# Attention taken three images at a time, with split 16-bit projections and 128-row heads

### What does this kernel compute?

```python
# h: (128 images, 169 tokens, 128), float32
x = layernorm(h)
q = sigmoid(x @ Wq); k = sigmoid(x @ Wv); v = sigmoid(x @ Wk)
score = einsum('bqu,bku->bqk', q, k) / sqrt(128)
masked = where(triu(ones(169, 169)), -inf, score)   # a token sees only earlier tokens
attn = softmax(masked[:, 1:, :]), with a row of zeros for token 0
h = h + attn @ v
# router: logits = layernorm(h) @ Ws + bs; the expert is the argmax, its weight the largest probability
h = h + weight * expert(layernorm(h))
```

### What was edited?

The attention takes three images a step, in 43 steps. The head of an image is 127 rows, the three remainders of 42 rows share one tile of 126, and a step has four tiles. The projections (queries, keys, values) are no longer 32-bit matmuls: activations and weights are each split into a high and a low 16-bit part, ScalarE writes the high part and VectorE the low one, and three 16-bit matmuls (high by high, high by low, low by high) are summed. The "+ 1" on the queries goes from VectorE to ScalarE. The buffers of tanh and exp go from two to one, and the scores take two PSUM banks, the second shared with an output tile, so that part of the scores waits for the sums of the step before. A constant extra key makes the denominator never zero, so its max goes. Heads are handled as 128 rows, and the last one is sent outside the table by its index. Router batches are of up to five triples (20 tiles), and each is handled one step later. The embedding's write to hnT is in the new order.

```diff
-PAIRS = IMAGES // 2
-HEAD = 9 * GRID
+TRIPLES = -(-IMAGES // 3)
+HEAD = 127
 TAIL = TOKENS - HEAD
-PAIR = 2 * TOKENS
-
-BATCH = 4
-BATCHES = [(4 * b, 4) for b in range(14)] + [(56, 3), (59, 2), (61, 2), (63, 1)]
+TRIPLE = 3 * TOKENS
+TILES = 4
+
+X_H1, X_H0, X_T0 = 0, HEAD, 2 * HEAD
+X_H2 = X_T0 + 3 * TAIL
+BANK = 512
+
+BATCH = 5
+BATCH_SIZES = [2, 3, 5, 5, 5, 5, 5, 4, 3, 3, 2, 1]
+BATCHES = [(sum(BATCH_SIZES[:i]), n) for i, n in enumerate(BATCH_SIZES)]
+RING = 15
...
+        E_T, E_1 = 0, TAILS
+        E_0 = E_1 + HEAD
+        E_0T, E_Z0 = E_0 + HEAD, E_0 + TOKENS
+        E_1T = BANK
+        E_Z1 = E_1T + TAIL
+        E_2T = E_Z1 + 2 * TAIL
+        E_2 = E_2T + TAIL
+        E_COLS = E_2 + HEAD
+        TAIL_COLUMNS = [E_0T, E_1T - TAIL, E_Z1]
+        O_AT = 5 * BANK - (D + 1)
...
+                nc.scalar.activation(p_hi[:, :, :], kept.w_qkv[:, :, :], ACT.Copy, scale=W_SCALE).then_inc(s_phi, 1)
+
+                def x_high(p):
+                    if p >= 2:
+                        act.wait_ge(s_vps, p - 1)
+                    if p == TRIPLES - 1:
+                        act.wait_ge(s_init, INITS)
+                    nc.scalar.activation(x_hi[:, p % 2, :], hnT[:, p * TRIPLE:(p + 1) * TRIPLE], ACT.Copy).then_inc(s_xhi, 1)
 
                 def tanh_qk(p):
                     act.wait_ge(s_qkps, p + 1)
-                    if p >= 2:
-                        act.wait_ge(s_qk, p - 1)
-                        act.wait_ge(s_sps, p - 1)
-                    nc.scalar.activation(tqk[:, p % 2, :, :], qk_ps, ACT.Tanh, scale=0.5).then_inc(s_tqk, 1)
+                    if p >= 1:
+                        act.wait_ge(s_sps, p)
+                    nc.scalar.activation(tqk[:, :, :], qk_ps, ACT.Tanh, scale=0.5 / W_SCALE).then_inc(s_tqk, 1)
+
+                def plus_one_q(p):
+                    act.wait_ge(s_tqk, p + 1)
+                    nc.scalar.activation(tqk[:, 0, :], tqk[:, 0, :], ACT.Identity, bias=1.0).then_inc(s_qk, 1)
 
                 def tanh_v(p):
                     act.wait_ge(s_vps, p + 1)
-                    if p >= 2:
-                        act.wait_ge(s_ops, p - 1)
-                    nc.scalar.activation(v1[:, p % 2, :, 0:D], v_ps[:, 0:3 * D].rearrange("p (k e) -> p k e", k=3),
-                                         ACT.Tanh, scale=0.5).then_inc(s_v, 1)
+                    if p >= 1:
+                        act.wait_ge(s_ops, p)
+                    nc.scalar.activation(v1[:, :, 0:D], v_ps.rearrange("p (k e) -> p k e", e=D), ACT.Tanh,
+                                         scale=0.5 / W_SCALE).then_inc(s_v, 1)
 
                 def exp_scores(p):
                     act.wait_ge(s_sps, p + 1)
-                    if p >= 2:
-                        act.wait_ge(s_ops, p - 1)
-                    nc.scalar.activation(e[:, p % 2, :], s_ps[:, 0:E_COLS], ACT.Exp, scale=SCORE_SCALE)\
-                        .then_inc(s_e, 1)
+                    if p >= 1:
+                        act.wait_ge(s_ops, p)
+                    nc.scalar.activation(e[:, :], s_ps, ACT.Exp, scale=SCORE_SCALE).then_inc(s_e, 1)
...
+                x_high(0)
                 for n in range(STEPS):
-                    if 0 <= n - 2 < PAIRS:
+                    if 0 <= n - 2 < TRIPLES:
                         copy_hT(n - 2)
-                    if n < PAIRS:
+                    if n + 1 < TRIPLES:
+                        x_high(n + 1)
+                    if n < TRIPLES:
                         tanh_qk(n)
+                        plus_one_q(n)
...
+                def x_low(p):
+                    dve.wait_ge(s_xhi, p + 1)
+                    if p >= 2:
+                        dve.wait_ge(s_vps, p - 1)
+                    nc.vector.tensor_tensor(x_lo[:, p % 2, :], hnT[:, p * TRIPLE:(p + 1) * TRIPLE], x_hi[:, p % 2, :],
+                                            ALU.subtract).then_inc(s_xlo, 1)
...
-                    nc.vector.tensor_scalar(den[:, 0, :], o[:, :, D], 1e-30, None, ALU.max).then_inc(s_den, 1)
-                    dve.wait_ge(s_den, 2 * p + 1)
-                    nc.vector.reciprocal(den[:, 1, :], den[:, 0, :]).then_inc(s_den, 1)
-                    dve.wait_ge(s_den, 2 * p + 2)
-                    dve.wait_ge(s_hin[p % HINS], 48 * (p // HINS + 1))
-                    b = batch_of(p)
-                    if b >= 4:
-                        dve.wait_ge(s_sc[b % 4], scattered(b - 4))
-                    for k in range(3):
+                    nc.vector.reciprocal(den[:, :], o[:, :, D]).then_inc(s_den, 1)
+                    dve.wait_ge(s_den, p + 1)
+                    dve.wait_ge(s_hin[p % HINS], 16 * sum(loads_of(i) for i in range(p % HINS, p + 1, HINS)))
+                    if before[p] is not None:
+                        b = batch_of(before[p])
+                        dve.wait_ge(s_sc[b % 4], scattered(b))
+                    for k in range(TILES):
                         last = nc.vector.scalar_tensor_tensor(
-                            out=pay[0:N[k], p % RING, k, 0:D], in0=o[0:N[k], k, 0:D],
-                            scalar=den[0:N[k], 1, k:k + 1], in1=hin[0:N[k], p % HINS, k, :],
-                            op0=ALU.mult, op1=ALU.add)
-                    last.then_inc(s_h2, 1)
+                            out=pay[0:ROWS[k], slot(p), k, 0:D], in0=o[0:ROWS[k], k, 0:D], scalar=den[0:ROWS[k], k:k + 1],
+                            in1=hin[0:ROWS[k], p % HINS, k, :], op0=ALU.mult, op1=ALU.add)
+                        last.then_inc(s_h2 if k == TILES - 1 else s_tail, 1)
 
                 def moments(p):
+                    nc.vector.tensor_scalar(pay[:, slot(p), :, D + 3].bitcast(I32), kept.col(C_ID0, TILES), float(p * TRIPLE),
...
+                    placing, choosing, rooting = (batch_ending(n - lag) for lag in (4, 3, 2))
+                    if placing is not None:
+                        read_ranks(placing)
+                    if choosing is not None and placing is None:
+                        read_logits(choosing)
+                    if n + 1 < TRIPLES:
+                        x_low(n + 1)
                     if n == 0:
                         more_inits()
                     if n == 1:
                         centre_w_s()
-                    if 0 <= n - 1 < PAIRS:
+                    if placing is not None:
+                        place(placing)
+                        if choosing is not None:
+                            read_logits(choosing)
+                    if choosing is not None:
+                        choose(choosing)
+                    if rooting is not None:
+                        rstd(rooting)
+                    if 0 <= n - 1 < TRIPLES:
                         add_attended(n - 1)
                         moments(n - 1)
-                    if (b := batch_ending(n - 1)) is not None:
-                        rstd(b)
-                    if (b := batch_ending(n - 3)) is not None:
-                        place(b)
-                    if (b := batch_ending(n - 2)) is not None:
-                        choose_a(b)
-                        choose_b(b)
                     split_b2(n)
...
+                    hi, lo = x_hi[:, p % 2, :], x_lo[:, p % 2, :]
+                    pe.wait_ge(s_xlo, p + 1)
                     if p >= 1:
                         pe.wait_ge(s_tqk, p)
+                    else:
+                        pe.wait_ge(s_plo, 1)
                     for k in range(2):
-                        last = nc.tensor.matmul(qk_ps[:, k, :], kept.w_qkv[:, k, :], x, start=True, stop=True)
+                        nc.tensor.matmul(qk_ps[:, k, :], p_hi[:, k, :], hi, start=True, stop=False)
+                        nc.tensor.matmul(qk_ps[:, k, :], p_hi[:, k, :], lo, start=False, stop=False)
+                        last = nc.tensor.matmul(qk_ps[:, k, :], p_lo[:, k, :], hi, start=False, stop=True)
                     last.then_inc(s_qkps, 1)
 
                 def values(p):
-                    x = hnT[:, p * PAIR:(p + 1) * PAIR]
+                    hi, lo = x_hi[:, p % 2, :], x_lo[:, p % 2, :]
                     if p >= 1:
                         pe.wait_ge(s_v, p)
                     else:
                         pe.wait_ge(s_init, INIT_V)
-                    for k, at in enumerate((X_A, X_B)):
-                        nc.tensor.matmul(v_ps[0:HEAD, k * D:(k + 1) * D], x[:, at:at + HEAD],
-                                         kept.w_qkv[:, 2, :], start=True, stop=True)
-                    nc.tensor.matmul(v_ps[0:2 * TAIL, 2 * D:3 * D], x[:, X_TAILS], kept.w_qkv[:, 2, :],
-                                     start=True, stop=True).then_inc(s_vps, 1)
+                    for k in range(TILES):
+                        at, v = slice(X_AT[k], X_AT[k] + N[k]), v_ps[0:N[k], k * D:(k + 1) * D]
+                        nc.tensor.matmul(v, hi[:, at], p_hi[:, 2, :], start=True, stop=False)
+                        nc.tensor.matmul(v, hi[:, at], p_lo[:, 2, :], start=False, stop=False)
```

(116 more changed lines are left out.)

287 lines of the change are left out of this document (140 added, 147 removed).

### What does the profiler show before the change?

One profiled execution on the slowest core, in us unless ns is written; L12 is line 12 of the kernel. 1 busy time (PEld: TensorE's weight loads), 2 busy tenths in 40 slices (PEclk: granted clock), 3 DMA queues, 4 the chain that ended last, 5 costly groups with the idle time before them and its releaser, 6 DMA issues. The chain is left out here.

```text
span 914.1 us, 27036 instructions
## 1 busy us (share of the span) xinstructions
PE 816.5 (89%) x7876; PEld 751.3 (82%) x7889; DVE 727.9 (80%) x2874; ACT 600.5 (66%) x1378; POOL 581.3 (64%) x670
## 2 busy tenths in 40 slices
PE   3569999999699999999999999249999999999994
PEld 2569999999488888989889999238999999999983
DVE  5779999999678777777777778737888888888872
ACT  2658999999544444444444444038899898989982
POOL 3429999999204655666656557705666666687764
PEclk9779999999799999999999999669999999999997
DMA  9957988984414333322222222322332323233320
GB/s 357 426 204 271 327 305 286 332 292 172 146 32 127 98 87 93 89 77 68 68 73 74 70 70 59 98 56 64 86 88 83 90 76 86 76 90 85 90 71 5
DMA packets 74800, 122.20 MB, mean 134 GB/s; under 512 B 14845, under 2 KB 63359, under 8 KB 72026
## 3 DMA queue, kind: packets, MB, share of 16 engines
q1 hardware_dynamic: 60058, 98.06, 32.3%
q0 software_dynamic: 14080, 22.55, 8.2%
q10 hardware_dynamic: 576, 0.54, 0.2%
HBM read 85.77 MB, written 36.29 MB: 134 GB/s over the span
## 5 line engine op out<-in xcount | busy, mean ns | idle before, releaser
L807 POOL DMA_INDIRECT rows_by_expert<-attn_payload,attn_row_index x192 | 194.5, 1013 | 162.6 <-DVE attn_row_index L1060 108.4
L1406 POOL DMA_INDIRECT out<-ffn_out_rows,ffn_rows x184 | 201.6, 1096 | 108.0 <-DVE ffn_x_n L1467 64.9
L618 PE MATMUL bank<-tok_scaled_weights,tok_x_row 128*128 128x128 f32 x1216 | 144.8, 276 | 4.0 <-DVE tok_scaled_weights L539 3.5
L618 PEld LDWEIGHTS bank<-tok_scaled_weights,tok_x_row 128*128 128x128 f32 x1216 | 140.6, 192 | 7.4 <-DVE tok_scaled_weights L539 6.1
L1435 ACT ACTIVATE ffn_gelu<-bank,b_sb 128x256 f32<-128x256 f32 x368 | 143.8, 481 | 2.6 <-PE bank L1536 2.6
L406 POOL TENSOR_SCALAR tok_scaled_weights<-tok_w,tok_gamma 128x128 f32<-128x128 f32 x169 | 116.7, 700 | 23.1 <-PE bank L603 19.3
L1552 PE MATMUL bank<-w_hi,ffn_gelu_hi 128*128 x736 | 131.1, 219 | 0.0
L1484 DVE TENSOR_TENSOR ffn_gelu_lo<-ffn_gelu,ffn_gelu_hi 128x1024 f16<-128x1024 f32 x92 | 112.7, 1225 | 22.7 <-ACT ffn_gelu_hi L1446 20.6
L1554 PE MATMUL bank<-w_hi,ffn_gelu_lo 128*128 x736 | 130.3, 219 | 0.0
L1553 PE MATMUL bank<-w_lo,ffn_gelu_hi 128*128 x736 | 130.2, 219 | 0.0
L336 ACT ACTIVATE tok_scaled_weights<-tok_w,tok_gamma 128x128 f32<-128x128 f32 x355 | 115.6, 388 | 19.1 <-PE bank L603 8.9
(11 more groups left out here) (206 smaller groups left out, 1976.1 us busy)
## 6 DMA issues: line engine op xcount, KB each, us to landing
tok_x_row<-x_tiles SPq DMA_DIRECT2D x13, 3328.0 KB, 12.3
ffn_rows<-rows_by_expert SPq DMA_DIRECT2D x92, 132.0 KB, 2.2
hnT<-x_img SPq DMA_DIRECT2D x8, 1352.0 KB, 22.2
h_rows<-tok_h_row SPq DMA_DIRECT2D x13, 832.0 KB, 13.1
attn_h_in<-h_rows SPq DMA_DIRECT2D x64, 117.0 KB
attn_w_ffn_f<-w SPq DMA_DIRECT2D x8, 512.0 KB, 3.9
attn_h_in<-h_rows SPq DMA_DIRECT2D x128, 26.0 KB
rows_by_expert<-attn_payload,attn_row_index POOLq DMA_INDIRECT x192
```

The costliest lines, as they stand in the source:

```text
L618: last = nc.tensor.matmul(o, tile(t, k), wg[:, t % 4, k, :], start=False, stop=k == TILES_IN - 1 and i == n - 1)
L807: nc.gpsimd.indirect_dma_start(out=kept.by_expert[:, :], out_offset=bass.IndirectOffsetOnAxis(ap=idx[0:n, b % 4, 3 * j + k:3 * j + k + 1], ...
L1406: nc.gpsimd.indirect_dma_start(out=out[:, :], out_offset=bass.IndirectOffsetOnAxis(ap=pay[:, j % SLOT_UNROLL, k, D + 3:D + 4].bitcast(I32) ...
```

### What were the times without the change?

| what | value |
|---|---|
| median of three runs | 915.81 us |
| the profiled execution, its span | 916.01 us, 914.1 us |
| PE busy in 340 to 400 us (attention) | 59.39 of 60 us, granted clock 1.00 |
| DVE, ACT, POOL busy in 340 to 400 us | 45.92, 27.96, 35.27 us |
| one step on PE, from start to start: queries and keys 1.16, logits 0.59, attention output 1.18, values 0.65, scores 1.00, ranks (one step in four) 0.41, transposes 0.32 | 5.31 us with ranks |
| DVE per batch, by operation means: rstd, choice, placement | about 2.1, 1.7, 1.7 us |
| PE busy in 570 to 600 us (end of attention) | 5.20, 2.19 and 0.66 us of each 10 |
| POOL busy in the same three stretches | 7.38, 7.78 and 5.12 us of each 10 |

### What happened to the run time?

Change in run time: -1.4%.

The changed kernel takes 903.22 us (median of four runs, 899.33 to 903.3), the kernel before 915.47 us: 12.3 us less, a ratio of 0.9856 with a 95% interval of 0.9828 to 0.9883. The spans of the profiled executions are 901.4 and 914.1 us.

A forecast was written before the change was run, and what follows sets the result against it. TensorE was taken to bound the attention: 38 us saved less 25 given back made about 13 us, taken as 17 since the loop should close less tightly in some steps. Forecast 899 us, range 884 to 914.

The forecast's parts named there:

- TensorE sets the time: Attention: TensorE is busy nearly throughout, and a step of three images takes about 6.55 us, ranks included.
- gross gain: Attention on TensorE: 64 steps of some 320 us become 43 steps of 282 us, 38 us less before give-backs.
- Every routing step gives back 0.65 us: Attention steps with routing: a loop of ScalarE's high part, VectorE's low part and sums takes 7.2 us, 0.65 over TensorE.
- the weight conversion: Attention steps where expert weights are converted: some 3 us more given back, besides about 17 us from the loop.
- The start costs 2.5 us: Start of the attention: the first step needs the split of weights and activations, about 2.5 us.
- The end costs 3 us more: End of the attention: GpSimd has 23 scatters left after the last full step, where about 20 were; 3 us more.
- From a sum of 13 us to a forecast of 17: Whole kernel: 38 less 25 gives about 13 us, raised to 17 as the loop should close less tightly in some steps.
- The rival, 920 us: Attention: single buffers make nearly every step 7.5 us through tanh, exp and routing; 920 us, slower by over 0.2% given 0.12.

### Why the prediction came out right, and where not

The forecast was 899 us in a range of 884 to 914, faster with 0.84; measured were 903.22 us.

The main cause of the measured outcome: TensorE's clean time an image fell from 2.45 to 2.18 us, 31 us over the attention, of which 13 reached the end; 11 went into longer steps, 2.5 into the start and 4.7 into the end. Of the 31 us some 24 come from the 16-bit projections (with 32-bit ones the clean step of three images is 7.10 us and not 6.55), the rest from taking three images at a time. But neither half of the change brings its share to the end alone. Three images a step with 32-bit projections took 910.90 us, two images a step with 16-bit projections 913.97 us, both together 903.22, against 915.8 us. ("Three images a step" stands here for all of the change but the projections: the larger tiles and batches, the single buffers, the extra key and the "+ 1" on ScalarE, which were not taken apart.) The first saves 4.9, the second 1.8, the pair more than the sum, since the 16-bit parts add work to VectorE, which with two images a step has little room (about 2.15 us an image of TensorE's 2.26) and with three has more (1.55 of 2.18). The times are measured. That VectorE's room explains the whole interaction of 5.9 us is argued from the busy times and not isolated; the move of the "+ 1" off VectorE, about 0.2 us an image, may be part of it.

**TensorE sets the time, and its clean step shrinks to 6.55 us for three images.** Right that TensorE sets it, and the parts were near: queries and keys 1.29 us for 1.3, values 0.70 for 0.7, output 1.63 for 1.65, scores 1.68 for 1.5. That the step came to the same 6.55 us is partly luck: the forecast had 0.2 us of ranks in it, and the measured step has none, as the ranks, 0.90 us a batch of five, come on top. The gross gain was put at 38 us, 320 us of attention before less 282. The steps before took 329.3 us together, as their mean is 5.15 and not 5.0 us, so by the same reckoning the gross gain was about 48 us (the 31 us from clean step to clean step, and the 16 us by which the steps before were over theirs).

**Every routing step gives back 0.65 us, about 17 us in all, since VectorE, ScalarE and TensorE close a loop through the low and high parts.** This step failed in its mechanism. The loop was put at 7.2 us, while the terms given for VectorE (3.6, 0.6 and 2.1 us) add up to 6.3; nothing was given for the remaining 0.9. In the trace, routing steps without a weight split before them took 6.55 us plus the ranks, and the wait of the next scores for VectorE's sums came to 1.3 us in three waits from 260 to 540 us, the longest 0.8. The main cause of what was given back is the place of the expert weights' splits: where one comes right before a step that opens with routing work, VectorE reads the finished batch's logits or ranks late, TensorE waits 1.25 to 1.74 us, and the granted clock mostly falls to half for about 3.4 us. Four such steps, 9.71 to 11.03 us long where a clean one takes 6.55, held 16.3 of the 27.5 us over clean length. With the splits moved to other steps, and nothing else, the kernel took 893.16 us; with seven instead of three of them put before a step that reads logits, 912.78 us. The prediction priced the weight conversion at 3 us and did not see that it collides with the routing. That its sum came near is luck: a gross gain about 10 us too small stood against a give-back in the steps about 7 us too small (27.5 us for 17 and 3).

**The start costs 2.5 us.** Right: the first matmul of the attention starts at 245.12 us and not at 242.65.

**The end costs 3 us more, as 23 scatters are left after the last full step.** The mechanism is right and the size was off: the 23 scatters follow each other every 1.29 us, where 19 were left before, they start only after a pause of 3.02 us, and the end is 4.7 us longer. With the last batches placed finer, on top of the moved weight splits, the pause shrank to 0.92 us and the kernel took 889.21 for 893.16 us.

**From a sum of 13 us to a forecast of 17.** The sum, 13 us, was the better figure: the measured gain is 12.3.

**The rival, 920 us, in which single buffers close the loop in nearly every step.** Its own terms (43 steps of 7.5 us for 320 us, 2.5 more at the start and 3 at the end) give 924 us and not 920. It did not come: with tanh and exp in one buffer each, TensorE still runs its steps back to back at 6.55 us.

### What carries over to other kernels?

An operation moved rarely and off the critical path (here eight weight splits in 43 steps) still has a place in an in-order engine's stream. Look at what stands right behind it before you call it free: here one list of step numbers was worth 10 us, nearly as much as the whole change. And a faster matmul path has to be fed: the same 16-bit projections saved 7.7 us in the kernel whose VectorE had room in the shorter step and 1.8 us in the one where it had little. Work out the busy time per unit of work of the engines that prepare the operands against the new step first.

Read step lengths one by one. The mean (7.21 us) suggested a small loss everywhere; the list showed clean steps of 6.55 and four of about 10 us.

### What did the runs show of the hardware?

A wait of TensorE costs more than its length. After waits of 1.25 to 1.74 us between dense stretches the granted clock mostly fell from 1.00 to 0.50, 2.4 to 1.2 GHz, 1 to 2 us after the matmuls had set in again, and came back 3.4 us later: 1.7 us lost on top. It did not always fall (it did after all four such waits in the changed kernel, and after seven of eight with more splits before the routing): the wait of 1.74 us at the same step was followed by a fall in the changed kernel and by none with more splits before the routing, and with 32-bit projections waits of 1.32 us were followed by a fall in one step (11.21 us long) and not in another (9.55 us). In the kernel before, waits of 1.24 and 1.52 us in the first 40 us of the attention left the clock at 1.00. After waits of up to 0.84 us in the steady steps none showed; the shortest wait with a fall behind it was 0.98 us, near the end of the attention (at 546 us) of the kernel with the finer last batches. One of the four runs of the changed kernel took 899.33 us at a mean clock of 0.952, the others 903.2 to 903.3 at 0.947; with more splits before the routing three of ten took 909.3 to 909.9 us at 0.943 to 0.945, the others 912.5 to 913.5 at 0.939 to 0.940. The Trainium skill, in Perfetto Trace Analysis, section Matmul Optimizations, says that the matmul engine scales its power with utilization, so that matmuls should run back to back in batches; by that rule the kernel with the splits moved away should lose the falls, and it did: its clock stays at 1.00 from 340 to 520 us, where the changed kernel has 0.98.
